# Tensor-scalar additions instead of tensor-tensor additions between GpSimd's scatter DMAs

**Profile.** The page is one execution under the profiler, slowest core; times in us unless marked ns, Lnnn a source line. Parts: engine busy times, 40 slices in busy tenths (PEclk is TensorE's granted clock), DMA queues, the critical chain, the costliest instruction groups (busy, mean ns, idle before and its releaser), DMA issues.

```text
span 297.7 us, 6723 instructions
## 1 busy us (share of the span) xinstructions
PE 271.2 (91%) x2029; PEld 253.7 (85%) x2029; DVE 220.7 (74%) x536; ACT 152.1 (51%) x347; POOL 227.8 (77%) x357
## 2 busy tenths in 40 slices
PE   8998798999999999999999999999999799899910
PEld 8898696898888889999998999999999698799810
DVE  4977999978898888999856777777785564861176
ACT  2875534544434555555537777777765453551000
POOL 5999836888888888888504888888888888887150
PEclk9999999999999999999999999999999999955555
DMA  6968900111111111511132555454545551111795
GB/s 221 344 238 297 303 9 20 51 46 48 50 50 52 51 53 51 157 41 52 51 111 80 152 145 152 136 157 145 160 121 154 160 154 44 46 35 44 239 395 211
DMA packets 33326, 37.38 MB, mean 126 GB/s; under 512 B 5534, under 2 KB 26142, under 8 KB 33294
## 3 DMA queue, kind: packets, MB, share of 16 engines
q1 hardware_dynamic: 27390, 25.89, 28.1%
q0 software_dynamic: 4320, 9.38, 8.9%
q10 hardware_dynamic: 1584, 1.73, 1.6%
HBM read 19.61 MB, written 17.37 MB: 124 GB/s over the span
## 4 chain that ended last, share of the span: by engine, by line
PE 69%; DVE 18%; issue 4%; DMA 4%; SPq 2%; ACT 1%; ACTq 0%; DVEq 0%
PE bank L762 9%; PE bank L944 9%; PE bank L787 8%; PE bank L932 5%; PE bank L933 4%; PE bank L934 4%; PE bank L777 4%; DVE acc L366 3%; PE bank L722 3%; PE bank L724 3%; PE bank L723 3%; PE bank L679 3%; DVE neg_max L1216 3%; PE bank L804 3%; DVE z_sb L1223 3%
## 5 line engine op out<-in xcount | busy, mean ns | idle before, releaser
L649 POOL DMA_INDIRECT rows_y<-xn,row_i x71 | 76.4, 1076 | 25.5 <-ACT xn L1121 14.4
L631 POOL DMA_INDIRECT slots_x<-xn,slot_i x64 | 63.4, 990 | 11.7 <-issue 10.2
L1020 ACT ACTIVATE feat<-z_sb 128x512 f32<-128x512 f32 x64 | 40.0, 632 | 61.7 <-DVE z_sb L1223 61.7
L1216 DVE TENSOR_REDUCE neg_max<-bank 128x16 f32<-128x512 f32 x60 | 39.9, 683 | 10.5 <-PE bank L724 10.4
L1223 DVE TENSOR_TENSOR z_sb<-bank,neg_max 128x512 f32<-128x512 f32 x60 | 39.8, 683 | 0.5
L944 PE MATMUL bank<-w_down,feat 128*128 128x128 f32 x284 | 38.6, 276 | 0.1
L762 PEld LDWEIGHTS bank<-v_aug,feat 128*128 128x128 f32 x256 | 32.5, 205 | 6.2 <-issue 4.7
L1121 ACT ACTIVATE xn<-bank,x_tile 128x128 f32<-128x128 f32 x71 | 23.0, 364 | 26.7 <-PE bank L944 26.6
L762 PE MATMUL bank<-v_aug,feat 128*128 128x36 f32 x256 | 33.2, 289 | 2.5 <-DVE att L1246 2.4
L944 PEld LDWEIGHTS bank<-w_down,feat 128*128 128x128 f32 x284 | 35.2, 192 | 0.3 <-issue 0.3
L932 PE MATMUL bank<-xT_high,w_high 128*128 128x256 f32 x112 | 34.1, 304 | 1.1 <-issue 0.6
(11 more groups left out here) (200 smaller groups left out, 577.7 us busy)
## 6 DMA issues: line engine op xcount, KB each, us to landing
slots_x<-w_down SPq DMA_DIRECT2D x40, 144.0 KB, 2.2
w_down<-w_expert_dram SPq DMA_DIRECT2D x43, 128.0 KB, 2.2
x_tile<-slots_x SPq DMA_DIRECT2D x28, 144.0 KB, 2.5
acc<-x_dram SPq DMA_DIRECT2D x8, 256.0 KB, 5.6
w_up<-w_expert_dram SPq DMA_DIRECT2D x8, 256.0 KB, 4.3
xn<-rows_y SPq DMA_DIRECT2D x8, 256.0 KB, 5.9
w_up<-rows_y SPq DMA_DIRECT2D x8, 256.0 KB, 5.9
out_dram<-acc ACTq DMA_DIRECT2D x5, 256.0 KB, 2.0
```

The costliest lines, as they stand in the source:

```text
L631: pool.indirect_dma_start(slots_x, bass.IndirectOffsetOnAxis(slot_i[k][:, i:i + 1], 0), xn[:, j, :], None).then_inc(scattered[n % FLIGHT], 16)
L649: pool.indirect_dma_start(rows_y, bass.IndirectOffsetOnAxis(row_i[:, n:n + 1], 0), y_tile(k, t), None)\
L1020: act.activation(feat[par][n][:, :], z_sb[n][:, :], ACT.Exp).then_inc(feat_ready, 1)
L1216: dve.tensor_reduce(neg_max[n][:, :], args(n, f), AX_X, ALU.max, negate=True).then_inc(z_negmax, 1)
```

**Starting point.**

| what | before |
|---|---|
| median of 3 runs | 299.19 us (296.41 to 300.32) |
| the profiled execution's own time | 299.47 us |
| its span, first to last instruction | 297.7 us |
| mean granted TensorE clock | 0.937 |
| PE busy | 271.2 us (91%) |
| DVE busy | 220.7 us (74%) |
| POOL busy | 227.8 us (77%) |
| ACT busy | 152.1 us (51%) |
| share of the chain that ended last | PE 69%, DVE 18%, issue 4%, DMA 4% |

**Reference program.**

```python
xn = (x - mean) / sqrt(var + 1e-5)
attn = linear_attention(xn) @ w_out + b_out
ffn = xn + sum over the 2 best experts of gate * ((relu(xn @ wg) * (xn @ wp)) @ wo)
out = x + attn + ffn
```

**Patch.** GpSimd's addition of a half tile of `xn` becomes a multiplication of `acc` by a per-row scalar and an addition of another: x + xn = x * (1 + rstd) + shift, with shift = -mean * rstd, which the kernel already computes. The scalars 1 + rstd of all tiles are made by one new VectorE instruction behind the statistics, and GpSimd waits for it once, ahead of its first addition.

```diff
+        one_and_rstd = sb("one_and_rstd", [P, NT])
...
+        one_and_rstd_set = sem("one_and_rstd_set")
...
             def add_xn(n):
 
                 j, cols = half_tile(n)
-                pool.tensor_tensor(acc[:, j, cols], acc[:, j, cols], xn[:, j, cols], ALU.add).then_inc(base_added, 1)
+                pool.tensor_scalar(acc[:, j, cols], acc[:, j, cols], one_and_rstd[:, j:j + 1], shift[:, j:j + 1],
+                                   ALU.mult, ALU.add).then_inc(base_added, 1)
...
             pool.wait_ge(weights_set, TOPK)
+            pool.wait_ge(one_and_rstd_set, 1)
             add_xn(0)
...
                 if g >= 1:
                     scale_and_shift(g - 1)
+            dve.tensor_scalar(one_and_rstd[:, :], rstd[:, :], 1.0, None, ALU.add).then_inc(one_and_rstd_set, 1)
```

**Effect.** Change in run time: +2.5%.

| what | before | after |
|---|---|---|
| median of 5 runs | 299.19 us (296.41 to 300.62) | 306.27 us (305.71 to 308.0) |
| ratio after to before, 95% interval | | 1.0247 (1.0212 to 1.0283) |
| the profiled execution's own time | 299.47 us | 308.0 us |
| its span | 297.7 us | 306.2 us |
| mean granted TensorE clock | 0.937 | 0.917 |

The account below looks back on a forecast made before the run. It took GpSimd's scatter chain and TensorE's attention steps, ending almost together, to bound the experts' start: 7 to 9 us of waiting, some 0.15 us for VectorE and 1.5 us for the clock gave 308.5 us, range 303.5 to 314.

Parts of the forecast that it names:

- Two chains of almost equal length: Ahead of the experts, GpSimd's scatters end about 0.7 us before TensorE needs their rows; longer turns beyond that become waiting.
- The size of the new addition: GpSimd's addition on 64 columns takes 455 to 490 ns instead of 333; times 63, 7.7 to 9.9 us more.
- The way to the other side: GpSimd's addition takes about 390 ns at 64 columns; delay 3.6 us less 0.7, time 302 us, within 2%.
- The clock: At the first experts, TensorE's idle wait may lower its granted clock: 1.5 us added.
- VectorE's new instruction: The extra VectorE addition early in the kernel costs some 0.15 us.

**Why the prediction was right in time and direction, and wrong in one term.**

The main cause: GpSimd's typical turn of one addition and one scatter went from 1.515 to 1.625 us, because a tensor-scalar instruction with two per-row scalar tiles costs more on 64 columns than the tensor-tensor addition, in itself and at its neighbours (the gap ahead of it and the scatter behind it). Over 63 turns that is 6.9 us; with a few longer turns the last scatter started 7.8 us later (152.71 instead of 144.88 us), and the sorted rows came later with it. TensorE waited for them for 4.05 us and started on the rows 7.45 us later than before. The median time rose by 7.1 us, from 299.19 to 306.27.

- **Two chains of almost equal length** (the prediction: the scatters end about 0.7 us before TensorE needs their rows, so what is added to GpSimd's turns is lost). Right. The first row load moved by 8.6 us (147.40 to 156.01) and the first row transposes by 7.45 us (150.87 to 158.32), so the slack was about 1.2 us (an estimate from these two traces). Of the 8.6 us, 7.8 are the scatters; the other 0.8 is a longer way from the last scatter to the load in this execution, which no run ties to the change. The slack differs between executions: TensorE's early steps can be late themselves. In the profiled execution after the change it was ready only at 154.27 us, as it had been granted 0.57 and 0.58 of its clock from 50 to 56 and from 56 to 62 us, against 1.00 before; hence a wait of 4.05 and not of about 7 us. With the new additions done as whole tiles behind every second scatter, the last scatter started at 143.97 us and the kernel took 299.21 us, ratio 1.0035 (0.9997 to 1.0072): the loss lay in this chain.
- **The size of the new addition** (the prediction: 455 to 490 ns on 64 columns, from the layer norm's 784 ns on 128, hence 7.7 to 9.9 us by the additions alone). Wrong; this is the term that was mis-sized. The addition took 397 ns in the mean, and the additions' own busy time rose by 4.1 us (21.3 to 25.4). Missing from the sum were the scatters behind them, which rose from 990 to 1031 ns (2.6 us in all), and the gaps ahead of the additions (1.4 us). Together they make the 7.9 us, so the sum came out near by two errors against each other. With the old tensor-tensor addition on 93 columns, so that it took 397 ns too, the scatters stayed at 997 ns, the last one started 4.4 us later than before and the kernel took 303.37 us: the addition's length alone is little more than half of the lengthening. The layer norm's tensor-scalar instruction was a poor model: the additions of 128 columns took about 446 ns where the layer norm's instruction took 785 ns in the same execution. Why that one is so much dearer no run here shows; its operations, its scalar tiles, its output and its place in the stream all differ.
- **The way to the other side** (the prediction: if the addition took about 390 ns, the time would be 302 us). Its condition came true and its time did not, for the same reason: the cost at the gaps and scatters was left out.
- **The clock** (the prediction: the idle time lets the granted clock fall, 1.5 us). By the traces right: 0.50 at the first experts instead of 1.00, and 4.66 instead of 3.18 us from their first up matmul to their first down matmul, 1.5 us. The other traces agree: in the four kernels whose TensorE waited 3 us or more for the rows the clock there was 0.50 and the stretch took 4.1 to 4.8 us; in the four with the rows there in time it was 1.00, and 3.2 us. No run kept TensorE busy during the wait. The later start on the rows and this stretch make 7.45 + 1.5 = 8.9 us; the spans of the two profiled executions differ by 8.5 us (306.2 and 297.7), the medians by 7.1.
- **VectorE's new instruction** (the prediction: some 0.15 us). With this instruction and GpSimd's wait for it alone, and the old additions, the kernel took 299.18 us beside 299.36 us, ratio 0.9989 (0.9947 to 1.0031): too small to be seen.

What of the instruction is dear was seen with constants in place of the two scalar tiles: the addition took 265 instead of 397 ns, the scatters 1001 instead of 1031 ns, and the kernel 298.68 us. With the scalar tiles typical additions took 366 ns on 32 columns, 392 on 64 and 446 on 128: some 0.83 ns a column on a fixed part of about 340 ns (54 columns, at 394 ns, do not fit this line). The tensor-tensor addition took 330 ns on 64 columns and 394 on 93: 2.2 ns a column on about 190 ns. So the change buys cheaper columns with a dearer start, and at 64 columns the start weighs more: at these widths the fixed parts decide. The Trainium skill, "GPSIMD Engine Reference", section 4.1 Engine selection, calls one-input operations on GpSimd roughly line-rate and two-input ones about twice as slow as VectorE. The slopes of 0.83 and 2.2 ns agree with one-input operations being the cheaper ones by the column; no run here sets VectorE beside them. The Trainium skill, "Perfetto Trace Analysis", section GPSIMD Engine Instruction, advises to time GpSimd by the distance between starts. The traces agree: the turns, 1.515 and 1.625 us, differ by 0.11 us, and the additions' own durations, 330 and 392 ns, by 0.062 us.

**What to carry to other kernels.**

Between DMA issues on GpSimd, judge an instruction by the whole turn, from one issue's start to the next one's: its own duration showed 4.1 us of the 7.9 us here. The instruction with per-row scalars was paid mostly per instruction here, so give it wide tiles or constants: in its own duration it meets the tensor-tensor form near 110 columns (an estimate, from 340 + 0.83 n and 190 + 2.2 n), and with the 0.05 us more at its neighbours nearer 145. And where two engines' chains end within about a microsecond of each other, a longer turn on the one that looks idle enough (77% busy) moves the whole kernel, while a shorter one brings nothing, as the 298.68 us with constants show. A wait that one trace shows (4.05 us here) need not be the size of the loss (7.1 us): the waiting engine's own work may have moved as well.

**What was not expected of the hardware.**

The duration of a scatter depended on the instruction ahead of it: typically 0.955 us behind another scatter, 0.985 behind a tensor-tensor addition (0.988 behind one of 394 ns), 0.997 behind a tensor-scalar with constants, and 1.018 behind one with scalar tiles. On 54 columns the tensor-scalar form took 394 ns, no less than the 392 ns on 64, and its scatters 1.034 us; the kernel took 308.77 us, 2.5 us more than on 64. Why is open.
